# First layer of a graph network in pairs of sorted tiles, with the node stage and the one-hots inside its loop, and the last nodes in half blocks

**Profile.** One profiled execution on the slowest core, in us unless ns is written; L12 is line 12 of the kernel. 1 busy time (PEld: TensorE's weight loads), 2 busy tenths in 40 slices (PEclk: granted clock), 3 DMA queues, 4 the chain that ended last, 5 costly groups with the idle time before them and its releaser, 6 DMA issues. The chain is left out here.

```text
span 5524.1 us, 107253 instructions
## 1 busy us (share of the span) xinstructions
PE 4456.9 (81%) x26903; PEld 3712.0 (67%) x26903; DVE 3893.1 (70%) x6483; ACT 2673.7 (48%) x4444; POOL 3611.2 (65%) x3369
## 2 busy tenths in 40 slices
PE   6747677667767777766679999999999999999788
PEld 3326566556656666655568888888888888888655
DVE  8844444444444444443389999999999999999655
ACT  3311111111111111111178888888888888888522
POOL 2127777777777777774077777777777777777200
PEclk8878988999898888898789999999999999999888
DMA  5456666666666666664466666666666666666322
GB/s 199 187 211 201 198 192 203 201 201 198 200 200 197 201 200 200 196 197 156 169 191 189 188 187 188 188 189 185 187 188 189 188 189 189 190 190 188 95 97 90
DMA packets 444435, 1021.07 MB, mean 185 GB/s; under 512 B 145876, under 2 KB 174040, under 8 KB 442840
## 3 DMA queue, kind: packets, MB, share of 16 engines
q1 hardware_dynamic: 309240, 679.93, 36.8%
q0 software_dynamic: 133120, 327.37, 21.1%
q10 hardware_dynamic: 2016, 13.08, 0.6%
HBM read 691.60 MB, written 328.41 MB: 185 GB/s over the span
## 5 line engine op out<-in xcount | busy, mean ns | idle before, releaser
L971 POOL DMA_INDIRECT e_xa<-xa_table,e_xa_idx x1664 | 1884.8, 1133 | 694.4 <-issue 495.8
L624 POOL DMA_INDIRECT e_vals<-y_table,e_y_idx x1664 | 1663.2, 1000 | 584.3 <-issue 457.0
L668 DVE TENSOR_TENSOR acc<-e_ps_span,acc 128x192 f32 x1664 | 595.3, 358 | 1190.3 <-DVE acc L668 609.2
L586 ACT COPY e_edge_a<-e_ps_a 128x1024 f32<-128x1024 f32 x416 | 420.9, 1012 | 1835.7 <-PE e_ps_a L579 1773.1
L705 PE MATMUL e_ps_span<-e_picks,e_vals 128*128 128x192 f32 x3328 | 746.1, 375 | 628.1 <-DMA e_vals<-y_table,e_y_idx 435.1
L705 PEld LDWEIGHTS e_ps_span<-e_picks,e_vals 128*128 128x128 f32 x3328 | 628.1, 216 | 760.9 <-DVE acc L668 731.6
L579 PE MATMUL e_ps_a<-w1a_e,e_ea 128*128 128x256 f32 x3328 | 890.0, 416 | 75.1 <-DMA e_ea<-in_ea_T 75.1
L579 PEld LDWEIGHTS e_ps_a<-w1a_e,e_ea 128*128 128x128 f32 x3328 | 707.7, 216 | 169.1 <-DMA e_ea<-in_ea_T 72.2
L1011 PE MATMUL e_psB<-w1b_c,e_hT 128*128 128x128 f32 x3328 | 687.3, 288 | 0.0
L1012 PE MATMUL e_psB<-w1b_c,e_hT 128*128 128x128 f32 x3328 | 644.8, 276 | 0.0
L1055 ACT ACTIVATE e_hT<-e_psT,gn1a 128x512 f32<-128x512 f32 x832 | 632.8, 761 | 3.4 <-PE e_psT L986 3.3
(11 more groups left out here) (181 smaller groups left out, 5625.5 us busy)
## 6 DMA issues: line engine op xcount, KB each, us to landing
edge_a<-e_edge_a SPq DMA_DIRECT2D x416, 512.0 KB
e_edge_a<-edge_a SPq DMA_DIRECT2D x416, 512.0 KB
e_ea<-in_ea_T SPq DMA_DIRECT2D x416, 256.0 KB
y_table<-t_y SPq DMA_DIRECT2D x98, 512.0 KB, 2.7
e_vals<-y_table,e_y_idx POOLq DMA_INDIRECT x1664
e_xa<-xa_table,e_xa_idx POOLq DMA_INDIRECT x1664
sums<-e_window_sums SPq DMA_DIRECT2D x416, 32.2 KB
n_sums<-sums SPq DMA_DIRECT2D x28, 451.5 KB, 3.9
```

The costliest lines, as they stand in the source:

```text
L624: nc.gpsimd.indirect_dma_start(vals[:, slot, j, :], None, k.y.rearrange("n (r c) -> (n r) c", r=R), bass.IndirectOffsetOnAxis(ap=y_idx[:, ...
L668: nc.vector.tensor_tensor(span, ps_span[:, at_slot(slot, SUM), j, 0:SPAN], span, ALU.add).then_inc(added_up, 1)
L971: nc.gpsimd.indirect_dma_start(xa[:, s, j, :], None, k.xa, bass.IndirectOffsetOnAxis(ap=xa_idx[:, s, j:j + 1], axis=0)).then_inc(gathered[ ...
```

**Starting point.**

| what | us |
|---|---|
| median of three runs (5509.7 to 5527.51) | 5514.38 |
| the profiled execution, and its span | 5525.89, 5524.1 |
| sort and table `y` | 0 to 322 |
| weights | 322 to 366 |
| first layer's loop (416 quads) | 366 to 2574 |
| first node stage | 2574 to 2756 |
| second layer's loop (416 quads) | 2756 to 5184 |
| last node stage | 5184 to 5524 |
| busy over the span: PE, VectorE, GpSimd, ScalarE | 4456.9, 3893.1, 3611.2, 2673.7 |

**Reference program.**

```python
# layer 0: per-relation product, gathered per edge, summed at src
y = einsum('ni,rio->rno', x, weight)
x1 = layernorm(x + segment_sum(y[edge_type, dst], src, N) + bias)
# layer 1: an edge network, its mean at dst, a node network
h = relu(group_norm(concat(x1[src], edge_attr) @ W1a + b1a))     # 256 wide, 8 groups
h = relu(group_norm(h @ W1b + b1b))                              # 128 wide
agg = segment_sum(h, dst, N) / max(count(dst), 1)
g = relu(group_norm(concat(x1, agg) @ W2a + b2a))                # 256 wide
out = layernorm(x1 + g @ W2b + b2b)
```

**Change tried.** The first layer's one-hots widen from 192 to 256 columns, and two neighbouring sorted tiles of a unit share one: their products are accumulated in PSUM and added to `acc` once. Quads are reordered so that each step takes the same pair position of all units in turn; `acc` then fills from low nodes to high, and the node stage (`copy_node` to `save_node_products`) runs in the loop, one tile of nodes every four steps, with a lag of 44 steps. A second flag checks that no later quad reaches back. The product of `x1` with the upper half of `W2a` is taken there too and stored (`ux`). The second layer's one-hots (`hot`) are made in the first loop, stored in DRAM and loaded by the second. The index copy moves from VectorE to ScalarE. Of the second layer's loop, `near` and `moved` go, the square roots `sd` go to PSUM, and one sum buffer `psM` is left of two. The weights are centred and split by GpSimd beside the sort, by halving sums. The last nodes run in 28 half blocks, software pipelined; the mean division follows the product, and the final mean subtraction is replaced by centred weights.

```diff
-K1 = 2
+K1 = 1
+HOT = (QT + 1) * WIDTH
-SPAN = 192
+SPAN = 256
+PAIRS = 2
+COVER = 10
...
 # phase_tables, GpSimd, beside the sort (SyncE and VectorE of phase_weights before)
+                for to, source in loads:
+                    nc.gpsimd.dma_start(to, source).then_inc(weights_in, 16)
+            pool.wait_ge(weights_in, 16 * len(loads))
+            for w_all, parts, groups in both:
...
+                while half >= 1:
+                    nc.gpsimd.tensor_tensor(to[:, :, 0:half], of[:, :, 0:half], of[:, :, half:2 * half], ALU.add).then_inc(centred, 1)
...
+                nc.gpsimd.tensor_scalar(m, to[:, :, 0], 1.0 / each, None, ALU.mult).then_inc(centred, 1)
+                nc.gpsimd.tensor_tensor(v, v, spread(m, parts, each), ALU.subtract).then_inc(centred, 1)
...
+            for to, n in copies:
+                for i in range(3):
+                    nc.gpsimd.dma_start(to[i:i + 1, :], part[n][0:1, i, :]).then_inc(rows_out, 16)
+            pool.wait_ge(rows_out, 16 * 3 * len(copies))
             pool.wait_ge(made, 2)
             nc.gpsimd.tensor_scalar(k.centre[:], k.eye[:], -1.0 / C, None, ALU.add).then_inc(biased, 1)
             # ... and then the bias is added to acc, block by block
...
-def phase_weights(nc, k):
-def phase_nodes1(nc, k):
 def phase_edges0(nc, k):
+    KEEP, STORE = 2, 3
+    NODE = DEEP * (COVER + 1)
+    SQUARE, VAR, SCALE, SAVE_X1, KEEP_T, KEEP_A, SAVE_A = NODE + 3, NODE + 4, NODE + 5, NODE + 8, NODE + 10, NODE + 15, NODE + 17
-        ps_span = ctx.enter_context(nc.psum_tensor("e0_ps_span", [P, RING, QT, SLOT], FP32))
-        ps_a = ctx.enter_context(nc.psum_tensor("e0_ps_a", [P, RING, QT * H], FP32))
+        ps_span = ctx.enter_context(nc.psum_tensor("e0_ps_span", [P, RING, BANK], FP32))
+        ps_a = ctx.enter_context(nc.psum_tensor("e0_ps_a", [P, QT * H], FP32))
+        ps_node = ctx.enter_context(nc.psum_tensor("e0_ps_node", [P, RING, BANK], FP32))
+        ps_xa = ctx.enter_context(nc.psum_tensor("e0_ps_xa", [P, 2, H], FP32))
...
         def vector_steps(dve, windowed):
                     if (q := at(0)) is not None:
-                        nc.vector.tensor_copy(y_idx[:, slot, :], k.y_rows[:, bass.ds(q * QT, QT)]).then_inc(y_ready, 1)
                         nc.vector.tensor_tensor(picks[:, slot], ..., ALU.is_equal).then_inc(picks_ready, 1)
+                        nc.vector.tensor_tensor(hot[:, slot, 0:QT * WIDTH]..., spread(k.rel[:, bass.ds(q * QT, QT)], P, WIDTH), ALU.is_equal)
+                        nc.vector.tensor_tensor(hot[:, slot, QT * WIDTH:HOT]..., spread(k.step[:, bass.ds(q, 1)], P, WIDTH), ALU.is_equal)
                     if (q := at(SUM)) is not None:
+                        firsts = [dve.value_load(k.src_first[0:1, bass.ds(q * PAIRS + j, 1)], ...) for j in range(PAIRS)]
                         dve.wait_ge(spans_ready, q + 1)
-                        for j in range(QT):
-                            first = dve.value_load(k.src_first[0:1, bass.ds(q * QT + j, 1)], min_val=0, max_val=NODES)
+                        for j in range(PAIRS):
-                            nc.vector.tensor_tensor(span, ps_span[:, at_slot(slot, SUM), j, 0:SPAN], span, ALU.add).then_inc(added_up, 1)
+                            nc.vector.tensor_tensor(span, ps_span[:, at_slot(slot, SUM), j * SPAN:(j + 1) * SPAN], span, ALU.add).then_inc(added_up, 1)
+                    if (i := tile_at(slot, at, VAR)) is not None:
+                        sum_squares(dve, i)
+                    if (i := tile_at(slot, at, SCALE)) is not None:
+                        scale_node(dve, i)
         def tensor_steps(pe, windowed):
                     for j in range(QT):
-                        last = nc.tensor.matmul(ps_span[:, slot % RING, j, 0:SPAN], vals[:, slot, j, :], picks[:, slot, j, :], start=True, stop=True)
+                        last = nc.tensor.matmul(ps_span[:, slot % RING, half * SPAN:(half + 1) * SPAN], vals[:, slot, j, :], picks[:, slot, j, :],
+                                                start=j % PAIRS == 0, stop=j % PAIRS == PAIRS - 1)
+                    if (i := tile_at(slot, at, NODE)) is not None:
+                        centre_node(pe, i)
+                    if (i := tile_at(slot, at, SCALE)) is not None:
+                        turn_node(pe, i)
+                    if (i := tile_at(slot, at, KEEP_T)) is not None:
+                        multiply_node(pe, i)
         def scalar_steps(act, windowed):
+                    if (q := at(0)) is not None:
+                        if had(q, DEEP):
+                            act.wait_ge(gathered[slot], uses(q - DEEP, slot, 16 * QT, DEEP))
+                        nc.scalar.copy(y_idx[:, slot, :], k.y_rows[:, bass.ds(q * QT, QT)]).then_inc(y_ready, 1)
+                    if (q := at(KEEP)) is not None:
+                        keep_products(act, at_slot(slot, KEEP, DEEP), q)
+                    # copy_node, square_node, root, keep_turned, keep_node_products at their lags
...
+            sp.dma_start(k.hot[bass.ds(q, 1)]..., hot[:, s, :]).then_inc(hot_stored[s], 16)
+            sp.dma_start(k.x1[bass.ds(i * P, P), :], x1[:]).then_inc(x1_out, 16)
+            sp.dma_start(k.xa[bass.ds(i * P, P), :], xa[:, 0, :]).then_inc(xa_out, 16)
+            sp.dma_start(k.ux[bass.ds(i * P, P), :], xa[:, 1, :]).then_inc(xa_out, 16)
 def phase_edges1(nc, k):
-        sd, rs = (sb(f"e1_{n}", [P, RING, 2, QT * G], FP32) for n in ("sd", "rs"))
-        near = sb("e1_near", [P, RING, QT, WIDTH], FP32)
-        moved = sb("e1_moved", [P, RING, WIDTH], FP32)
+        rs = sb("e1_rs", [P, RING, 2, QT * G], FP32)
+        hot = sb("e1_hot", [P, DEEP, HOT], FP32)
+        sd = pb("e1_sd", [P, RING, 2, BANK // (2 * RING)])[:, :, :, 0:QT * G]
...
+                    sp.dma_start(hot[:, s, :], k.hot[bass.ds(q, 1)].rearrange("a p m -> (a p) m")).then_inc(hot_in[s], 16)
...
-                            last = nc.tensor.matmul(psM[0:WIDTH, s, 0:SW], near[:, s, j, :], h[:, s, j, :], start=j == 0, ...)
+                            last = nc.tensor.matmul(psM[0:WIDTH, 0:SW], hot[:, of, j * WIDTH:(j + 1) * WIDTH], h[:, s, j, :], start=j == 0, ...)
...
-                        nc.vector.tensor_tensor(near[:, s], ..., ALU.is_equal).then_inc(S["eq"], 1)
-                            nc.vector.tensor_scalar(moved[:, s, :], k.apart[:], k.step[:, bass.ds(q, 1)], None, ALU.is_equal).then_inc(S["moved"], 1)
 def phase_nodes2(nc, k):
-    LOAD, MEAN, HIDDEN, OUT, LAST, STORE = 0, 1, 2, 3, 4, 5
+    PARTS = ((0, 4), (4, NB))
+    TURN, HIDDEN, ROOT, BACK, OUT, LAST, STORE = 0, 1, 2, 3, 4, 5, 6
...
-                        nc.tensor.matmul(psU[:, j, :], k.ones3[:], k.b2a_row[:], start=True, stop=False)
-                        nc.tensor.matmul(psU[:, j, :], xT[:, s, j, :], k.w2a_x[:], start=False, stop=False)
-                        last = nc.tensor.matmul(psU[:, j, :], aggT[:, j, :], k.w2a_g[:], start=False, stop=True)
+                        last = nc.tensor.matmul(psU[:, c % RING, j, :], aggT[:, c % RING, j, :], k.w2a_g[:], start=True, stop=True)
...
+                        last = nc.vector.scalar_tensor_tensor(out=u[:, c % RING, j], in0=psU[:, c % RING, j], scalar=cnt[:, c % RING, j:j + 1],
+                                                              in1=ux[:, slot, first + j], op0=ALU.mult, op1=ALU.add)
```

More of the change, by code:

```diff
@@ L250, in _, with tables @@
         def _(pe):
-            def tables(x):
-                for t in y_tiles_at(x):
+            def tables(tiles):
+                for t in tiles:
                     slot = t % RING
@@ new lines, in _ @@
+            done = 0
+            both = [(k.wa_x[:, 0, :], P, G), (k.w1a_e[:], P, G), (k.w1b_c[:, 0, :], P, G), (k.w1b_c[:, 1, :], P, G), (k.wa_x[:, 1, :], P, G),
+                    (k.w2a_g[:], P, G), (k.w2b_c[:, 0, :], P, 1), (k.w2b_c[:, 1, :], P, 1)] + [(row[n][:], 1, rows[n][2]) for n in rows]
+            for w_all, parts, groups in both:
+                v = w_all.rearrange("p (g k) -> p g k", g=groups)
+                each = v.shape[2]
+                half, of = each // 2, v
+                while half >= 1:
+                    to = folded[0:parts, 0:groups * half].rearrange("p (g k) -> p g k", g=groups) if of is v else of
+                    nc.gpsimd.tensor_tensor(to[:, :, 0:half], of[:, :, 0:half], of[:, :, half:2 * half], ALU.add).then_inc(centred, 1)
+                    done += 1
+                    pool.wait_ge(centred, done)
+                    half, of = half // 2, to
+                m = mean[0:parts, 0:groups]
+                nc.gpsimd.tensor_scalar(m, to[:, :, 0], 1.0 / each, None, ALU.mult).then_inc(centred, 1)
+                pool.wait_ge(centred, done + 1)
+                nc.gpsimd.tensor_tensor(v, v, spread(m, parts, each), ALU.subtract).then_inc(centred, 1)
+                pool.wait_ge(centred, done + 2)
+                done += 2
@@ new lines, in _ @@
+            at = 0
+            for n in rows:
+                a, b, r, p3 = row[n][:], None, rest[n], part[n]
```

(183 more changed lines are left out.)

606 lines of the change are left out of this document (263 added, 343 removed).

**Forecast.** The prediction took GpSimd's gathers as nearly the first loop's limit, and VectorE and PE as busy nearly throughout the second. Savings of 42 + 100 + 147 + 187 + 95 = 571 off 5,514 gave 4,950 us, range 4,860 to 5,080.

**Outcome.** The kernel now needs 6.1% less time.

The changed kernel takes 5,181.69 us (median of 4 runs, 5,169.86 to 5,186.69) against 5,515.34 us before (the median with a fourth run beside the three above): a ratio of 0.9389, 95% interval 0.9367 to 0.9412. It is faster by 334 us, where 565 were forecast, and lies above the forecast range.

What follows compares the result with a forecast made beforehand.

Steps and rivals of the forecast that it cites:

- 5.05 us a quad in the first loop: First loop: from 5.3 us a quad, VectorE's additions shorten while the gathers stay; some 100 us less.
- the 211 us of idle time called issue: First loop: 211 of the 243 us before gathers are issue time, so one gather leaves every 1.27 us.
- what stretched the gathers of the second loop: Second loop: gathers of 1,133 ns seemed stretched by VectorE's reciprocal (540 ns) and moved one-hot (242 ns).
- 5.3 us a quad: Second loop: from 5.8 us; VectorE and GpSimd would need 5.1, PE at most 5.5; 187 us less.
- Before the loop: Before the first loop, at 366 us: preparing weights beside the sort saves most of 44 us, 42 less.
- the node stage under the loop: Node stage of 182 us: goes under the first loop but for the last tiles, about 35 us; 147 less.
- Last nodes: Last nodes, 340 us: lose the product of x1 and the serial chain by half blocks; about 245, 95 less.
- PE holds the second loop at 5.5: Second loop: a named way to a gain smaller than forecast, PE keeping the quad at 5.5 us.
- The added stores delay the gathers: A named way to a gain smaller than forecast: added stores delay the gathers, with 5,080 us given.
- The slower ending: Two sorted tiles span over 255 nodes, both layers run the general path, over 7,500 us; slower had chance 0.06.

**Why the prediction was wrong: it took a gather's time as fixed.**

The kernel became 334 us faster, and 565 were forecast. The direction was right, and the forecast was too far by 231 us. By stages, 188 of these are the first loop's, 63 the second's, 18 those of the time before the loops and 11 those of the node stage; the last nodes gave 49 back.

**The step that failed: 5.05 us a quad in the first loop.** The prediction read from the trace that GpSimd issues a gather every 1.27 us in the first loop, and concluded that four need about 5.1 us whatever else is done. With VectorE's part shorter, the loop would come down to 5.05 us, 100 us less. Instead it grew from 2,208 to 2,296 us, 5.52 a quad. The main cause: a gather that starts while VectorE works on an operation with two SBUF inputs is held to about the end of that operation, and the change made the longest such operation longer. An undisturbed gather takes 0.95 us; of 329 that started during the compare which makes the first layer's one-hots (picks), 87% took longer, by 0.52 us on average, and of 733 that started with VectorE idle none did. The mean of 993 ns that the prediction took as the gather's cost already held such waits, for the compare over 192 columns; the change widens it to 256, and the mean became 1,079 ns. GpSimd has no slack in this loop, so the holds add to its time. With the constants of the loop's compares read from PSUM, and nothing else altered, gathers took 951 ns, the loop 2,090 us (5.02 a quad) and the kernel 4,980.65 us, 201 us less than as changed (the kernel before took 5,534 us beside this run and 5,515 beside the changed kernel). With the compare narrowed to 192 columns again, and all else of the change kept, the loop took 2,204 us and the kernel 5,101.84.

The sum was also too low by itself. It counted only the 211 us of idle time called issue, 0.28 us a gather; but in every run at least 0.30 us stand before each gather, whatever the profile puts them down to, so that little of the rest could be saved. With gathers of 993 ns four need 5.19 us, and the forecast of 5.05 was below even the 5.1 that the sum gave. That the loop came to 5.02 us with the constants in PSUM does not bear the sum out: the holds were gone then.

The Trainium skill, "SBUF — State Buffer", section "Who interferes with whom", states that a VectorE instruction with two SBUF inputs contends with a GpSimd instruction that reads SBUF, as its second input comes through a read interface that both share, and that one with a single SBUF input outside the two-port modes does not. The trace agrees on both: excess up to 1.05 us under picks, whose two inputs are in SBUF, and none for 228 gathers that started during the addition of PSUM to `acc`.

**A cause that was named wrongly: what stretched the gathers of the second loop.** The prediction saw gathers of 1,133 ns there, and laid their length to the reciprocal (540 ns) and the compare for the moved one-hot (242 ns). The trace before says otherwise: of 1,460 gathers from 2,900 to 5,000 us, 365 started in the addition of the gathered rows (two SBUF inputs), with a mean excess of 0.53 us, 362 in the compare for the near one-hot (two SBUF inputs), with 0.21, and 2 in the reciprocal, with none. That 0.53 and 0.21 lie near the two times named was a coincidence; sorting the gathers by what ran at their start would have shown it, and the risk in the first loop with it. Another 365 started in the multiplication by the reciprocal roots, which has two SBUF inputs too, and 363 of them have no excess: these began within 0.03 us of its start. They held the multiplication instead, as its row beside that of the addition, of the same shape, shows (before, 3500 to 4500 us):

```profile
L1134 DVE TENSOR_TENSOR e_norm_a<-e_a,e_rs 128x1024 f32<-128x1024 f32 x174 | 221.8, 1275 | 0.0
L1115 DVE TENSOR_TENSOR e_a<-e_edge_a,e_xa 128x1024 f32<-128x1024 f32 x174 | 210.7, 1211 | 2.9 <-issue 1.7 <-DMA e_xa<-xa_table,e_xa_idx 0.5
```

**Second loop, mis-sized: 5.3 us a quad, and 5.54 came (2,304 us with its start and end).** VectorE did lose the two compares for the one-hots near and moved, but its busy time fell by 0.43 us a quad and not by their 0.65, as operations overlap in the records: in the trace before, the two took 0.33 and 0.17 us from one start to the next. VectorE is busy 5.29 us a quad, where 5.1 were forecast. And TensorE, for which the prediction allowed 5.5 and took 5.3, is busy 2,271 of 2,304 us, and its matmuls wait for nobody: it became the limit. With half of the edge network's second product left out of TensorE's work the loop fell to 2,256 us, and there VectorE (2,174 busy) was next. So 124 us came of 187. The gathers are held in this loop as well, but they got shorter (1,057 to 1,012 ns) when TensorE had less to do, so they follow the pace and don't set it; that holds cost nothing here is concluded from this, and no run takes them away.

**Before the loop, mis-sized: 24 us came of 42.** GpSimd's work on the weights fits beside the sort (150 us busy in the first 326 instead of 63 in 322). But the sort's stage ends at 326 instead of 322, and some 16 us remain before the loop in which the engines do little (VectorE is busy 4.9 us, TensorE 2.7) while the DMA engines move 298 GB/s.

**Right: the node stage under the loop.** 182 us became a tail of 46, and 35 were forecast. What the node work costs inside the loop is hidden, as the loop runs at 5.02 us a quad with it once the gathers aren't held.

**Last nodes, better than forecast:** 340 us became 196, and 245 were forecast. How much of the serial chain would stay was a guess, and it missed to the good side. VectorE is now busy 164 of 196 us, and TensorE's time fell from 269 to 146 us, with the product of x1 gone to the loop; no run separates the half blocks from that.

**The warnings.** Of the two named for a smaller gain, "PE holds the second loop at 5.5" came true. "The added stores delay the gathers" is not borne out: with the holds removed and all the stores in place, the DMA engines moved 256 GB/s in the first loop instead of 233, and it ran faster. The hold that made the first loop slower was not among them. The slower ending, a flag that sends both layers to the general path, did not come about.

**What to carry to other kernels.**

Before a gather's mean time on GpSimd is taken as its cost, look at its spread: if undisturbed ones take 0.95 us and some 1.9, find what VectorE ran when the long ones started. Where GpSimd sets the pace, give VectorE's two-input operations one input in PSUM, or keep them short: here constants moved to PSUM were worth some 200 us, and the compare took 1,217 ns instead of 1,220. Where another engine sets the pace, held gathers only follow it. GpSimd showed no wait in either loop, so that alone does not tell the two cases apart: see whether another engine is busy almost throughout (TensorE 2,271 of 2,304 us in the second loop, 1,788 of 2,296 in the first), and take work from it to see whether the pace changes.

**What the hardware showed that was not expected.**

- A held gather waits for the end of the operation under way, and not for the next one: with a second compare of 1.22 us right behind the first, the longest excess was 1.06 us, and the quad rose from 5.52 to 5.75 us only.
- The hold works both ways, but VectorE loses little. In the changed kernel's second loop, 2,800 to 4,900 us, the multiplication by the reciprocal roots took 1.274 us in the 192 quads in which a gather began within 0.03 us of its start, and 1.216 in the other 194. Picks took 1.251 us in the 18 such cases of 500 to 2,500 us, and 1.214 in 16 with its constant in PSUM. None of these gathers was held. The same page of the Trainium skill, "SBUF — State Buffer", section "SBUF: two separate sides", says that whichever of the two starts first has the shared interface for its whole instruction. The trace agrees that the first goes ahead, but a gather that is first delays VectorE by some 0.06 us and not for its 0.95; here the measurement decides.
- What sets a hold is an operation's place beside the gathers' rhythm of 1.25 us (0.95 and 0.30 between two): the compare that makes the second layer's one-hots (hot), right behind picks, met 87 gathers in 2,000 us; with one more compare of 1.2 us put between the two, it met 325 in 1,900 us.
